# Cross-attention and mixture of experts: zero-padded context, stand-in tokens from one batch, one-hots summed in one instruction

## The chip, the cores and the metric

The kernel runs on one core of a Trainium2 chip, as one program of five engines (TensorE, VectorE, ScalarE, GpSimd and SyncE, which issues most of the DMAs). The metric is the time of one execution in device microseconds (us); lower is better.

## The reference, cut to what matters

A layer of cross-attention (32 batches of 256 tokens, width 256, 16 heads of 16; the context has 256 rows of width 192), then a mixture of 64 experts of which each token takes three. An expert keeps the first 128 tokens that choose it.

```python
x = x + xattn(layernorm(x), ctx)        # 32 x 256 x 256, ctx 32 x 256 x 192
#   q = x @ q_w + q_b; k, v = ctx @ kv_w + kv_b; softmax(q k / 4) v per head; @ proj_w + proj_b
def ffn(x):                             # x = layernorm of the above, T = 8192 tokens
    logits = xf @ gate_w + gate_b       # E = 64
    top_l, top_i = top_k(logits, 3)
    gates = softmax(top_l)
    pos = cumsum(one_hot) at the token's expert, minus 1
    valid = pos < 128
    buf[fe, pos] = xf[tok]              # dropped where pos >= 128
    h = gelu(buf @ w1 + b1)             # 64 experts, 256 -> 1024
    y = h @ w2 + b2                     # 1024 -> 256
    out[tok] += y[fe, pos] * gates * valid
x = x + ffn(layernorm(x))
```

## The kernel before, in words

**Two stages.** The first runs the 32 batches through attention, the gate and the routing tables. The second runs the 64 experts: it gathers each expert's 128 rows from DRAM, multiplies, and adds the results into the output with an indirect DMA. The change touches the first stage and the few instructions between the two.

**The pipeline of the first stage.** Every engine has a function `iteration`, which is one turn of the pipeline and has sixteen steps, s = 0 to 15, one per head. In iteration i the batches i to i-5 are worked on at once and are called b0, b1_, b2_, b3, b4 and b5: b0 is projected to q and k, b1_ gets the scores for the row maxima (L462, reduced on VectorE in L871) and its v, b2_ gets the scores with the maxima subtracted (L472), the exponentials (L757) and their product with v (L485), b3 is projected, added to x and normalised again, and b4 is routed. The first and last iterations are written out, 6 to 29 run in a loop. Each engine executes its instructions in the order in which they are written; semaphores hold it where it needs another engine's result.

**Products for q, k and v.** Operands are split into two parts so that a product is three passes for each half of the contraction (`product`, L498 to L504). For q both halves have 128 rows. The context is 192 wide, so for k and v the second half has 64 rows (`DC2`); the passes go 128, 128, 128, 64, 64, 64, twice for the two halves of the output. On L503 stands the matmul. The weights' parts `wk` and `wv` are made on VectorE before the first batch (L998, L1001), the context's parts `c_parts` on ScalarE and GpSimd in each iteration (L803, L1168).

**From k to the next scores.** The k product (s = 6) is rounded on ScalarE (L748), its remainder taken on VectorE (L863, s = 7, behind the maximum of head 7), split once more on GpSimd (L1097, L1099, s = 8), stored to `k_dram` by SyncE (L362), loaded from there in another layout into `k_stack` (L335, three DMAs), and used by the scores of the next iteration (L462, s = 0). q takes the same way, earlier.

**Routing.** For b4, logits (L875), the eight largest (L881), the negated largest (L888, `neg_top`, the bias of ScalarE's exponentials in L774), indices (L890), three one-hots per token (L900, `hot`), and their sum in two additions (L907, `hot01`, and L911, `hots`). Behind it VectorE multiplies the sum with the exponentials (L918, `kept`), and TensorE counts positions (L608, L609). A slot of an expert that no token fills must still name a distinct token whose gate is zero there. For that, four matmuls (L613, L614) give each token's number, plus 256 if it chose the expert, and VectorE takes the minimum of each half tile (L965, `free`), so that every batch offers four tokens per expert; between the stages L1022 to L1025 add the tile's base and L658 transposes.

Of the kernel before, what the change touches and what calls it, by code (L numbers as in the profile page):

```python
# [70 lines left out]
class Batch:  # L71


    def __init__(self, half, parity):
        self.half, self.parity = half, parity
        self.n = half * 2 + parity
        self.valid = not isinstance(self.n, int) or 0 <= self.n < NB
# [32 lines left out]
def build(nc, x, ctx, q_w, q_b, kv_w, kv_b, proj_w, proj_b, gate_w, gate_b, w1, b1, w2, b2, out):  # L110
# [3 lines left out]
    with ExitStack() as stack:  # L114
# [27 lines left out]
        tile_base = sb("tile_base", [P, TILES])  # L142
# [51 lines left out]
        hot01 = sb("hot01", [P, NT, E], BF16)  # L194
# [11 lines left out]
        free = sb("free", [E, TILES * 2])  # L206
        free_low = sb("free_low", [E, TILES])
        borrowed = sb("borrowed", [E, 2, TILES])
# [63 lines left out]
        top_f_s, hot_s, hot01_s, hots_s = sem("top_f_s"), sem("hot_s"), sem("hot01_s"), sem("hots_s")  # L272
        kept_s, zrec_s, pos_s = sem("kept_s"), sem("zrec_s"), sem("pos_s")
        slot_s, tok_s, tile_s = sem("slot_s"), sem("tok_s"), sem("tile_s")
        free_s, borrowed_s, borrowed_p = sem("free_s"), sem("borrowed_s"), sem("borrowed_p")
# [17 lines left out]
        POOL_CONST = 15  # L293
        W_CONST = 12
# [154 lines left out]
        def _(pe):  # L449
            mm, tr = nc.tensor.matmul, nc.tensor.transpose  # L450

            def iteration(pair, odd):
# [53 lines left out]
                def project(w, src, rows2, done):  # L506
                    for half in range(2):
                        last = product(wa_ps[:, half], w, src, rows2, slice(half * P, (half + 1) * P), slice(0, S))
                    last.then_inc(done, 1)

                for s in range(NH):
# [16 lines left out]
                    if s == 4 and b0.valid:  # L528
# [4 lines left out]
                        project(wq, x_parts, P, q_p)  # L533
# [6 lines left out]
                    if s == 6 and b0.valid:  # L540
# [3 lines left out]
                        project(wk, c_parts[b0.parity], DC2, k_p)  # L544
                    if s == 11 and b1_.valid:
                        wait(pe, neg2_s, b1_.n * 2 + 1)
                        for t in range(NT):
                            last = product(wa_ps[:, t], c_parts[b1_.parity], wv, DC2, slice(t * P, (t + 1) * P), slice(0, D))
# [52 lines left out]
                    if s == 10 and b4.valid:  # L601
# [9 lines left out]

                        for t in range(NT):
# [3 lines left out]
                    if s == 13 and b3.valid:  # L616
                        wait(pe, rx_s, b3.n * NT + NT)
                        if b4.valid:
                            wait(pe, pos_s, (b4.n + 1) * (NT * TOPK))
                            wait(pe, free_s, b4.n + 1)  # L620
# [36 lines left out]
            pe.wait_ge(borrowed_s, 3)  # L657
            tr(wa_ps[:, 0, 0:E], borrowed[:].rearrange("e h b -> e (h b)"), ident[0:E, 0:E]).then_inc(borrowed_p, 1)  # L658
# [56 lines left out]
            pe.wait_ge(free_s, NB)  # L715
# [125 lines left out]
        def _(dve):  # L841
            v = nc.vector

            def iteration(pair, odd):
# [20 lines left out]

                for s in range(NH):
                    if b1_.valid:
# [93 lines left out]
                    if s == 11 and b4.valid:  # L961

                        wait(dve, before_p, b4.n + 1)
                        wait(dve, free_s, b4.n)
                        v.tensor_reduce(free[:, bass.ts(b4.n, 2 * NT)], wd_ps[0:E, 1].rearrange("e (h t) -> e h t", t=P // 2),  # L965
                                        AX.X, ALU.min).then_inc(free_s, 1)
# [21 lines left out]
            for w, nat, first in ((wq, q_nat, 0), (wk, k_nat, 0), (wv, k_nat, D)):  # L988
                for c in range(2):
# [30 lines left out]
            dve.wait_ge(free_s, NB)  # L1020
            half = free[:].rearrange("e (b h) -> e h b", h=2)
# [251 lines left out]
```

## Time and profile before

| | us |
|---|---|
| median of 3 runs | 1388.33 |
| lowest and highest | 1387.42, 1396.23 |
| the profiled execution | 1387.57 |
| its span, first to last instruction | 1385.8 |

| engine | busy us | share of the span |
|---|---|---|
| TensorE, matmuls | 1286.9 | 93% |
| VectorE | 767.7 | 55% |
| GpSimd | 703.6 | 51% |
| ScalarE | 668.5 | 48% |

The mean granted clock of TensorE is 0.974 of full speed. The shares are means over two unlike stages, so times below are read within one stretch. A time line gives start and length of an instruction in us from the start of the span, and, in brackets, how long the engine stood before it and for whom. A matmul's length runs to its modelled end and overlaps the next one's, so what a matmul costs is read from one start to the next.

### The profile page before, as it was taken

The page shows a single profiled execution, that of the slowest core. Times are in us where ns is not written, and L with a number is a line of the kernel's source. Part 1 is how long each engine was busy: PE and PEld are TensorE (multiplying, and loading weights), DVE is VectorE, ACT ScalarE, POOL GpSimd, SP SyncE. Part 2 cuts the span into 40 slices and gives each one's busy share as a digit, 9 for nine tenths or more (in the row PEclk, how much of TensorE's full clock was granted, in tenths as well). Part 3 has the DMA queues.
Part 4 walks back from the last instruction along what each step waited for, and adds up shares of the span by engine and source line. Part 5 has one row for each costly group of instructions (what it writes and reads, how often), then busy time and mean ns, then how long its engine had stood idle before and what let it go on. Part 6 is the DMA issues. An engine that isn't in the chain of part 4 may idle for free. (4 is left out here: it accounts for less than half of the span.)

```text
span 1385.8 us, 34977 instructions
## 1 busy us (share of the span) xinstructions
PE 1286.9 (93%) x10319; PEld 1049.0 (76%) x10319; DVE 767.7 (55%) x2394; ACT 668.5 (48%) x1636; POOL 703.6 (51%) x1171
## 2 busy tenths in 40 slices
PE   3899999999999999999999985989999899898897
PEld 2567777777777777777777754888888788788887
DVE  3467988889898988989898853111111111111111
ACT  3256666676766666666666651222323222222231
POOL 4236565666656566665756443334443343333343
PEclk9799999999999999999999996999999999999999
DMA  4546555555646555564655463989999999989993
GB/s 124 128 114 163 148 156 144 163 156 150 165 132 164 146 158 150 154 166 138 163 145 146 126 234 131 305 291 305 334 322 314 304 295 324 298 289 296 290 321 70
DMA packets 221917, 281.48 MB, mean 203 GB/s; under 512 B 17200, under 2 KB 190896, under 8 KB 221872
## 3 DMA queue, kind: packets, MB, share of 16 engines
q1 hardware_dynamic: 209584, 262.04, 62.2%
q0 software_dynamic: 12288, 18.88, 6.4%
q8 instruction: 23, 0.38, 0.1%
q14 instruction: 22, 0.18, 0.0%
HBM read 227.90 MB, written 52.43 MB: 202 GB/s over the span
## 5 line engine op out<-in xcount | busy, mean ns | idle before, releaser
L871 DVE TENSOR_REDUCE mx<-sm_ps 128x2 f32<-128x512 f32 x512 | 341.5, 683 | 67.2 <-PE sm_ps L462 66.7
L757 ACT ACTIVATE prob<-st_ps 128x512 f32<-128x512 f32 x512 | 293.1, 594 | 51.8 <-PE st_ps L472 48.6
L1230 POOL DMA_INDIRECT out<-prob,idx_out x64 | 102.9, 1608 | 257.6 <-DMA out<-prob,idx_out 185.4
L462 PE MATMUL sm_ps<-k_stack,q_stack 96*128 96x256 bf16 x1024 | 202.3, 280 | 8.9 <-DMA k_stack<-k_dram 7.2
L472 PE MATMUL st_ps<-q_stack,k_stack 98*128 98x256 bf16 x1024 | 196.9, 274 | 0.7 <-ACT prob L757 0.5
L829 ACT ACTIVATE prob<-sm_ps,b1c 128x128 f32<-128x128 f32 x256 | 73.1, 369 | 186.5 <-PE sm_ps L677 186.4
L829 ACT ACTIVATE prob<-st_ps,b1c 128x128 f32<-128x128 f32 x256 | 73.2, 369 | 178.3 <-PE st_ps L677 178.3
L485 PE MATMUL av_ps<-prob,v_ones 128*32 128x256 f32 x2048 | 138.6, 389 | 0.0
L462 PEld LDWEIGHTS sm_ps<-k_stack,q_stack 96*128 96x128 bf16 x1024 | 85.7, 101 | 58.7 <-issue 30.1
L677 PEld LDWEIGHTS sm_ps<-prob,w1r 128*128 128x128 f32 x1024 | 121.0, 194 | 2.5 <-DVE prob L1044 0.9
L677 PE MATMUL sm_ps<-prob,w1r 128*128 128x128 f32 x1024 | 121.3, 277 | 0.5 <-DVE prob L1044 0.5
L689 PE MATMUL wd_ps<-w2r,prob 128*128 128x256 f32 x512 | 121.3, 392 | 0.0
L677 PEld LDWEIGHTS st_ps<-prob,w1r 128*128 128x128 f32 x1024 | 119.3, 192 | 2.4 <-DVE prob L1044 0.8
L677 PE MATMUL st_ps<-prob,w1r 128*128 128x128 f32 x1024 | 119.6, 275 | 0.5 <-DVE prob L1044 0.5
L689 PE MATMUL av_ps<-w2r,prob 128*128 128x256 f32 x512 | 117.8, 384 | 0.0
L472 PEld LDWEIGHTS st_ps<-q_stack,k_stack 98*128 98x128 bf16 x1024 | 99.8, 98 | 16.0 <-ACT prob L757 1.9
L689 PEld LDWEIGHTS wd_ps<-w2r,prob 128*128 128x128 f32 x512 | 98.1, 197 | 13.6
L689 PEld LDWEIGHTS av_ps<-w2r,prob 128*128 128x128 f32 x512 | 96.0, 192 | 12.5
L485 PEld LDWEIGHTS av_ps<-prob,v_ones 128*32 128x32 f32 x2048 | 53.8, 109 | 49.6 <-issue 22.0
L1097 POOL TENSOR_SCALAR q_parts<-left 128x512 bf16<-128x512 f32 x32 | 19.8, 619 | 135.6 <-DVE left L863 135.6
L1044 DVE COPY prob<-wa_ps 128x256 f32<-128x256 f32 x32 | 13.6, 425 | 116.6 <-PE wa_ps L666 116.6
L503 PE MATMUL wa_ps<-c_parts,wk 128*128 128x256 f32 (+1 forms) x384 | 73.5, 317 | 3.2 <-DVE left L863 3.2
(155 smaller groups left out, 2340.4 us busy)
## 6 DMA issues: line engine op xcount, KB each, us to landing
w1r<-in_L_ffn_w SPq DMA_DIRECT2D x64, 1024.0 KB, 7.3
w2r<-in_L_ffn_w SPq DMA_DIRECT2D x64, 1024.0 KB, 5.6
q_dram<-q_parts SPq DMA_DIRECT2D x32, 384.0 KB, 2.7
k_dram<-k_parts SPq DMA_DIRECT2D x32, 384.0 KB, 3.2
q_stack<-q_dram SPq DMA_DIRECT2D x64, 192.0 KB, 3.5
k_stack<-k_dram SPq DMA_DIRECT2D x64, 192.0 KB, 3.1
rows_dram<-rows SPq DMA_DIRECT2D x32, 320.0 KB, 2.3
xb<-in_x SPq DMA_DIRECT2D x32, 256.0 KB, 3.6
```

Of the source, the lines that this page charges most:

```text
L462: last = mm(sm_ps[h % 2][:, t], q_stack[p][0:ROWS, h, t * P:(t + 1) * P], k_stack[p][0:ROWS, h, :], start=True, stop=True)
L472: last = mm(st_ps[h % 2][:, c], k_stack[p][0:ROWS_M, h, c * P:(c + 1) * P], q_stack[p][0:ROWS_M, h, :], start=True, stop=True)
L485: last = mm(av_ps[32 * j:32 * (j + 1), quad % 2], v_ones[b.parity][:, c, 4 * quad + j, :], prob[quad % 2][:, j, c, :], start=(c == 0), sto ...
L503: last = mm(o, left[0:k, a, c, first], right[0:k, b, c, second], start=(i == 0), stop=(i == len(passes) - 1))
L677: last = mm(h_ps[p][j // 4][:].rearrange("p a t -> p (a t)")[:, (j % 4) * CAP:(j % 4 + 1) * CAP], w1r[r][:, c, j * P:(j + 1) * P], gxT[p][ ...
L689: last = mm(y_all[p], hT[p][:, j, :], w2r[r][:, j, :], start=(j == 0), stop=(j == NJ - 1))
L757: nc.scalar.activation(prob[quad % 2][:, s % 4], st_ps[s % 2][:], ACT.Exp, scale=float(HD) ** -0.5).then_inc(prob_s, 1)
L829: nc.scalar.activation(hT[p][:, j, :], h_ps[p][j // 4][:].rearrange("p a t -> p (a t)")[:, (j % 4) * CAP:(j % 4 + 1) * CAP], ACT.Gelu, bia ...
L871: v.tensor_reduce(mx[b1_.parity][:, :, s], sm_ps[s % 2][:], AX.X, ALU.max).then_inc(mx_s, 1)
L1044: v.tensor_copy(gxT[p].rearrange("p c t -> p (c t)"), gxT_all[p]).then_inc(gxT_s, 1)
L1097: g.tensor_scalar(parts[:, order[1]], left[:], 0.0, 1.0, ALU.add, ALU.mult).then_inc(done, 1)
L1230: g.indirect_dma_start(out_rows[:, :], bass.IndirectOffsetOnAxis(ap=idx_out[p][:], axis=0), y[p], None, compute_op=ALU.add).then_inc(y_out ...
```

## The change

1. **Padding.** `wk`, `wv` and both `c_parts` get zeros in rows 64 to 127 of the second half, once, before the first batch (a clear of a 64x256 piece and eight copies of it on VectorE). `product` then always uses 128 rows. TensorE waits for 21 instead of 12 of VectorE's preparations.
2. **Stand-in tokens.** The matmuls of L613 and L614 are issued for the first batch only. Their result, negated, is kept as `taken` (64 experts x 256 tokens). `nearest_free` runs once for each of the sixteen steps of iteration 33, the first with no maxima to take: the eight largest of `taken`, then these eight replaced by -1e9. The 128 tokens so found are the stand-ins. `free`, its minimum in every batch, and the additions between the stages go.
3. **One-hots.** `hots` is one `tensor_reduce` over a view of `hot` in which the three one-hots of a token are innermost.
4. **Negated logit.** `neg_top` moves from VectorE (s = 2) to GpSimd (s = 3).

```diff
-                def product(o, left, right, rows2, first, second):
+                def product(o, left, right, first, second):
                     passes = [(c, a, b) for c in range(2) for a, b in PART_PAIRS]
                     for i, (c, a, b) in enumerate(passes):
-                        k = rows2 if c else P
-                        last = mm(o, left[0:k, a, c, first], right[0:k, b, c, second], start=(i == 0), stop=(i == len(passes) - 1))
+                        last = mm(o, left[:, a, c, first], right[:, b, c, second], start=(i == 0), stop=(i == len(passes) - 1))
...
-                        for t in range(NT):
+                        for t in range(NT if b4.first else 0):
                             mm(wd_ps[0:E, 1, t * P:(t + 1) * P], hots[:, t, :], far[:], start=True, stop=False)
                             last = mm(wd_ps[0:E, 1, t * P:(t + 1) * P], ones[0:1, 0:E], iota[0:1, :], start=False, stop=True)
...
+                def nearest_free(r):
+                    wait(dve, nearest_s, 2 * r)
+                    wait(dve, taken_s, 2)
+                    v.max(nearest[:, 8 * r:8 * r + 8], taken[:].rearrange("e t p -> e (t p)")).then_inc(nearest_s, 1)
+                    wait(dve, nearest_s, 2 * r + 1)
+                    v.match_replace(taken[:].rearrange("e t p -> e (t p)"), nearest[:, 8 * r:8 * r + 8],
+                                    taken[:].rearrange("e t p -> e (t p)"), -1.0e9).then_inc(nearest_s, 1)
                 for s in range(NH):
+                    if b1_.ended:
+                        nearest_free(s)
...
-                        v.tensor_scalar(neg_top[:], top[:, :, 0], -1.0, None, ALU.mult).then_inc(neg_top_s, 1)
+                        settle(dve)
...
                         wait(dve, hot_s, b4.n + 1)
-                        v.tensor_tensor(hot01[:], hot[:, :, 0, :], hot[:, :, 1, :], ALU.add).then_inc(hot01_s, 1)
-                        wait(dve, hot01_s, b4.n + 1)
                         wait(dve, before_p, b4.n)
                         wait(dve, count_s, b4.n * NT)
-                        v.tensor_tensor(hots[:], hot01[:], hot[:, :, 2, :], ALU.add).then_inc(hots_s, 1)
+                        with nc.allow_low_precision("sums of three zeros and ones"):
+                            v.tensor_reduce(hots[:], hot[:].rearrange("p t k e -> p t e k"), AX.X, ALU.add).then_inc(hots_s, 1)
...
-                        v.tensor_reduce(free[:, bass.ts(b4.n, 2 * NT)], wd_ps[0:E, 1].rearrange("e (h t) -> e h t", t=P // 2),
-                                        AX.X, ALU.min).then_inc(free_s, 1)
+                        if b4.first:
+                            for t in range(NT):
+                                v.tensor_scalar(taken[:, t, :], wd_ps[0:E, 1, t * P:(t + 1) * P], -1.0, float(-t * P),
+                                                ALU.mult, ALU.add).then_inc(taken_s, 1)
...
+            v.memset(cT[DC2:P, 1, :], 0.0).then_inc(const_d, 1)
             for parts, src in chunks:
                 v.tensor_copy(parts[0], src).then_inc(const_d, 1)
-            dve.wait_ge(const_d, len(chunks))
+            dve.wait_ge(const_d, 1 + len(chunks))
+            for padded in (wk, wv, c_parts[0], c_parts[1]):
+                for a in range(2):
+                    v.tensor_copy(padded[DC2:P, a, 1, :], cT[DC2:P, 1, :]).then_inc(const_d, 1)
...
+                    if s == 3 and b4.valid:
+                        wait(pool, top_s, b4.n * NT + NT)
+                        wait(pool, expl_s, b4.n * NT)
+                        settle(pool)
+                        g.tensor_scalar(neg_top[:], top[:, :, 0], -1.0, 0.0, ALU.mult, ALU.add).then_inc(neg_top_s, 1)
```

Three places show what stands in a row now. On TensorE, in a steady iteration at s = 10, between the position counts (from `hots` and `count`) and the next head's scores (into `sm_ps`, `st_ps`), there stood before:

```order
L609 MATMUL wd_ps<-count,ones 128x64
L613 MATMUL wd_ps<-far,hots 64x128
L614 MATMUL wd_ps<-iota,ones 64x128
L613 MATMUL wd_ps<-far,hots 64x128
L614 MATMUL wd_ps<-iota,ones 64x128
L462 MATMUL sm_ps<-k_stack,q_stack 128x256 x2
```

and now:

```order
L607 MATMUL wd_ps<-hots,earlier 128x64
L608 MATMUL wd_ps<-count,ones 128x64
L462 MATMUL sm_ps<-k_stack,q_stack 128x256 x2
L472 MATMUL st_ps<-q_stack,k_stack 128x256 x2
L502 MATMUL wa_ps<-wv,c_parts 128x256 x12
```

The scores now stand right behind the counts (the counts of both kinds alternate ahead of them as before).

On GpSimd, at the head of a steady iteration, x's remainder (`x_parts`) was followed by the addition of the projection bias (`xr`) and q's split:

```order
L1168 TENSOR_TENSOR c_parts<-cT,c_parts 64x256
L1121 TENSOR_TENSOR x_parts<-xT,x_parts 128x512
L1124 TENSOR_TENSOR xr<-xr,pb 128x512
L1097 TENSOR_SCALAR q_parts<-left 128x512
L1099 TENSOR_TENSOR q_parts<-left,q_parts 128x512
```

and now it is:

```order
L1181 TENSOR_TENSOR c_parts<-cT,c_parts 64x256
L1129 TENSOR_TENSOR x_parts<-xT,x_parts 128x512
L1134 TENSOR_SCALAR neg_top<-top 128x2
L1137 TENSOR_TENSOR xr<-xr,pb 128x512
L1105 TENSOR_SCALAR q_parts<-left 128x512
```

The negation has come in between the two.

On VectorE, in iteration 33, where L867 is the maximum and L869 the replacement, the steps 4 to 8 were:

```order
L900 TENSOR_TENSOR hot<-top_f,iota 128x384
L907 TENSOR_TENSOR hot<-hot 128x128
L911 TENSOR_TENSOR hots<-hot 128x128
L918 ISA kept,zsum<-expl,hots 128x64
L918 ISA zsum 128x1
```

and their first part is now (step 4 to the product with the exponentials, `kept`):

```order
L867 MAX nearest<-taken 64x8
L869 MATCH_REPLACE taken<-nearest,taken 64x256
L908 TENSOR_TENSOR hot<-top_f,iota 128x384
L867 MAX nearest<-taken 64x8
L869 MATCH_REPLACE taken<-nearest,taken 64x256
L867 MAX nearest<-taken 64x8
L869 MATCH_REPLACE taken<-nearest,taken 64x256
L918 TENSOR_REDUCE hots<-hot 128x128
L925 ISA kept,zsum<-expl,hots 128x64
```

A round of the search stands ahead of each step's own work, and one reduction in place of the two additions.

## Rows read from the trace of the kernel before

**Rows 1.** Busy us, steady iteration: PE, PEld, DVE, ACT, POOL, clock, DMA share.
```profile
...
302.90:327.00 24.10, 24.10 (x224) 18.38 (x224) 21.28 (x66) 15.96 (x36) 14.94 (x27) 1.00 0.57 153
...
```

**Rows 2.** Time line of TensorE in that iteration: start, length, line, operation.
```profile
...
308.07 1.67 PE L503 MATMUL wa_ps<-x_parts,wq 128*128 128x256 f32 x12
309.59 0.39 PE L462 MATMUL sm_ps<-k_stack,q_stack 96*128 96x256 bf16 x2
...
311.94 2.25 PE L503 MATMUL wa_ps<-c_parts,wk 128*128 128x256 f32 x12
314.13 0.39 PE L462 MATMUL sm_ps<-k_stack,q_stack 96*128 96x256 bf16 x2
...
319.04 0.19 PE L609 MATMUL wd_ps<-count,ones 128*128 128x64 bf16 x1
...
319.85 0.39 PE L462 MATMUL sm_ps<-k_stack,q_stack 96*128 96x256 bf16 x2
...
```

**Rows 3.** The tile k_stack, 318.9 to 327.2 us: starts, then time to landing.
```profile
...
L462 PEld LDWEIGHTS sm_ps<-k_stack,q_stack x12: 95/98/153, 319.8 to 327.0; 96*128 96x128 bf16 x12
...
L335 SPq DMA_DIRECT2D k_stack<-k_dram x3: 315/416/428, 322.6 to 323.4; - x3
...
DMA to landing us min/median/max: 2.8/2.9/2.9
```

**Rows 4.** The same view, 729 to 736.7 us.
```profile
...
L462 PEld LDWEIGHTS sm_ps<-k_stack,q_stack x12: 95/98/153, 729.4 to 736.6; 96*128 96x128 bf16 x12
...
L335 SPq DMA_DIRECT2D k_stack<-k_dram x3: 314/415/421, 732.1 to 732.9; - x3
...
DMA to landing us min/median/max: 2.9/2.9/3.0
```

**Rows 5.** Time line of TensorE, the third iteration's first scores.
```profile
...
60.15 0.61 PE L462 MATMUL sm_ps<-k_stack,q_stack 96*128 96x256 bf16 x2 [0.82 <-DMA k_stack<-k_dram]
...
```

**Rows 6.** Time lines before the first batch: TensorE, then VectorE.
```profile
...
12.64 1.12 PE L526 MATMUL wa_ps<-ident,xn 128*128 128x128 f32 x4 [4.16 <-DVE wv L1001]
...
8.33 0.48 DVE L998 CAST wv<-prob 128x256 fp32r<-128x256 f32 x2
...
```

**Rows 7.** Time lines of GpSimd (one row) and VectorE around the one-hot sum.
```profile
...
312.60 1.16 POOL L1099 TENSOR_TENSOR q_parts<-left,q_parts 128x512 bf16<-128x512 f32 x1
...
312.73 1.11 DVE L907 TENSOR_TENSOR hot<-hot 128x128 bf16<-128x128 bf16 x1
...
314.13 0.23 DVE L918 CUSTOM_DVE_ANT_0 kept<-expl,hots 128x64 f32<-128x64 f32 x1
...
314.79 0.69 DVE L871 TENSOR_REDUCE mx<-sm_ps 128x2 f32<-128x512 f32 x1
315.40 0.87 DVE L863 SCALAR_TENSOR_TENSOR left<-wa_ps,kb,k_parts 128x256 f32<-128x256 f32 x2
...
```

**Rows 8.** Groups of instructions by line, shapes apart: VectorE's reductions.
```profile
...
L871 DVE TENSOR_REDUCE mx<-sm_ps 128x2 f32<-128x512 f32 x512 | 341.5, 683 | 67.2 <-PE sm_ps L462 66.7
...
L965 DVE TENSOR_REDUCE free<-wd_ps 64x256 f32 x24 | 9.7, 406 | 0.0
...
```

**Rows 9.** The same view: maximum and index search over 64 elements.
```profile
...
L890 DVE FIND_INDEX8 top_i<-top,logit 128x8 uint32<-128x64 f32 x64 | 13.0, 211 | 0.0
...
L881 DVE MAX8 top<-logit 128x8 f32<-128x64 f32 x64 | 11.1, 215 | 0.5 <-DVE logit L875 0.5
...
```

**Rows 10.** Busy time by stretches: iteration 33.
```profile
...
805.00:822.20 17.20, 15.34 (x151) 9.55 (x151) 8.48 (x41) 11.38 (x24) 6.29 (x14) 1.00 0.53 181
...
```

**Rows 11.** Time lines of VectorE and GpSimd: negated logit, bias addition.
```profile
...
307.66 0.16 DVE L888 TENSOR_SCALAR neg_top<-top 128x2 f32<-128x2 f32 x1
...
306.52 1.27 POOL L1124 TENSOR_TENSOR xr<-xr,pb 128x512 f32<-128x512 f32 x1
...
```

**Rows 12.** Time line of the last iteration, TensorE and VectorE.
```profile
...
844.91 0.24 PE L609 MATMUL wd_ps<-count,ones 128*128 128x64 bf16 x1
...
846.16 0.42 DVE L965 TENSOR_REDUCE free<-wd_ps 64x4 f32<-64x256 f32 x1 [1.19 <-PE wd_ps L614]
...
```

More of the change, by code:

```diff
@@ L76, in __init__ @@
         self.n = half * 2 + parity
-        self.valid = not isinstance(self.n, int) or 0 <= self.n < NB
+        fixed = isinstance(self.n, int)
+        self.valid = not fixed or 0 <= self.n < NB
+        self.first, self.ended = fixed and self.n == 0, fixed and self.n == NB
 def batch(pair, odd, lag):
@@ L204, in build @@
         tile_no = sb("tile_no", [P, NT])
-        free = sb("free", [E, TILES * 2])
-        free_low = sb("free_low", [E, TILES])
-        borrowed = sb("borrowed", [E, 2, TILES])
+        taken = sb("taken", [E, NT, P])
+        nearest = sb("nearest", [E, P])
+        borrowed = sb("borrowed", [E, P])
         slot_tok = sb("slot_tok", [P, E], U32)
@@ L292, in build @@
         N_CONST = 6
-        POOL_CONST = 15
-        W_CONST = 12
+        POOL_CONST = 13
+        W_CONST = 21
         DVE_CONST = W_CONST + 4
@@ L496, in max_rows, with project @@
                     last.then_inc(mxT_p, 1)
-                def product(o, left, right, rows2, first, second):
+                def product(o, left, right, first, second):
                     passes = [(c, a, b) for c in range(2) for a, b in PART_PAIRS]
                     for i, (c, a, b) in enumerate(passes):
-                        k = rows2 if c else P
-                        last = mm(o, left[0:k, a, c, first], right[0:k, b, c, second], start=(i == 0), stop=(i == len(passes) - 1))
+                        last = mm(o, left[:, a, c, first], right[:, b, c, second], start=(i == 0), stop=(i == len(passes) - 1))
                     return last
-                def project(w, src, rows2, done):
+                def project(w, src, done):
                     for half in range(2):
-                        last = product(wa_ps[:, half], w, src, rows2, slice(half * P, (half + 1) * P), slice(0, S))
+                        last = product(wa_ps[:, half], w, src, slice(half * P, (half + 1) * P), slice(0, S))
                     last.then_inc(done, 1)
@@ L547, in iteration @@
                         for t in range(NT):
-                            last = product(wa_ps[:, t], c_parts[b1_.parity], wv, DC2, slice(t * P, (t + 1) * P), slice(0, D))
+                            last = product(wa_ps[:, t], c_parts[b1_.parity], wv, slice(t * P, (t + 1) * P), slice(0, D))
                         last.then_inc(v_p, 1)
@@ L619, in iteration @@
                             wait(pe, pos_s, (b4.n + 1) * (NT * TOPK))
-                            wait(pe, free_s, b4.n + 1)
+                            wait(pe, taken_s, 2)
                         for t in range(NT):
@@ L656, in _ @@
             pe.wait_ge(neg2_s, NB * 2)
-            pe.wait_ge(borrowed_s, 3)
-            tr(wa_ps[:, 0, 0:E], borrowed[:].rearrange("e h b -> e (h b)"), ident[0:E, 0:E]).then_inc(borrowed_p, 1)
+            pe.wait_ge(borrowed_s, 1)
+            tr(wa_ps[:, 0, 0:E], borrowed[:], ident[0:E, 0:E]).then_inc(borrowed_p, 1)
             def expert_turn(use, r):
@@ L1017, in _ @@
             ramp_down(iteration)
-            dve.wait_ge(free_s, NB)
-            half = free[:].rearrange("e (b h) -> e h b", h=2)
-            v.tensor_tensor(borrowed[:, 0, :], half[:, 1, :], tile_base[0:E, :], ALU.add).then_inc(borrowed_s, 1)
-            v.tensor_tensor(free_low[:], half[:, 0, :], half[:, 1, :], ALU.min).then_inc(borrowed_s, 1)
-            dve.wait_ge(borrowed_s, 2)
-            v.tensor_tensor(borrowed[:, 1, :], free_low[:], tile_base[0:E, :], ALU.add).then_inc(borrowed_s, 1)
+            dve.wait_ge(nearest_s, 2 * NH)
+            v.tensor_scalar(borrowed[:], nearest[:], -1.0, float(P), ALU.mult, ALU.add).then_inc(borrowed_s, 1)
             dve.wait_ge(tab_p, NB + 1)
```

16 lines of the change are left out of this document (5 added, 11 removed).

## The prediction

> **What bounds the kernel now.** I read the busy time by stretches first. One steady iteration, one batch through the pipeline, takes 24.1 us, TensorE is busy for all of it, VectorE for 21.3 [rows 1]. The 32 batches end near 805 us, and the experts behind them, which the change does not touch, take over a third of the span. So the question is what a shorter TensorE program is worth per batch, and how far it can shrink before another wait takes its place.
>
> The second view is the time line of TensorE in that iteration [rows 2]. The product for q has twelve matmuls, all 128 rows deep, and takes 308.07 to 309.59, 1.52 us. The product for k has twelve matmuls of the same width, six of them 64 rows deep, and takes 311.94 to 314.13, 2.19 us. So each of its four changes between 128 and 64 rows costs about 0.17 us. The same is seen behind the position counts: the last of those starts at 319.04, the next head's scores at 319.85, and the four small matmuls that find unassigned tokens (64 columns, alternately 128 rows and 1 row) fill the 0.75 us between, 0.03 of it the count's own.
>
> The third view is the one that decides: when the next batch's k lands. Its last load is issued at 323.4 and lands 2.8 to 2.9 us later, at 326.2; the scores that need it load their weights at 327.0 [rows 3]. In the iteration that ends at 736.6 the issue is at 732.9 and the landing at 735.9 [rows 4]. Worked out so for the 26 periods that end with iterations 5 to 30, the landing is 0.4 to 0.9 us early (one of 0.1), 0.6 in the mean. In iteration 2 it is already late: at 60.15 TensorE stands 0.82 us for it [rows 5]. So TensorE is the bound by only 0.6 us a batch, and behind it stands a loop: scores, k product, ScalarE and VectorE, GpSimd's split, the store to DRAM, the load back, next scores.
>
> **The padding.** Six changes of depth for k become none, likewise for v (the same pattern): 2.19 - 1.52 = 0.67 us less each. It costs VectorE a clear of 64x256 and eight copies of that size before the first batch. A copy of that kind comes every 0.24 us [rows 6], so nine of them are about 2.1 us. TensorE's first transposes stand 4.16 us for the weight splits on VectorE [rows 6], so this is all on the path: +2.1, less 0.7 for the first k product: **+1.4**. There is a counter-rule. These rows show the row depth costing time. The Trainium skill (TensorE: Matmul & The Clock Gate, "LDWEIGHTS (loading the stationary operand)") says that a load of 32 rows takes as long as one of 128; by that alone the padding is worth nothing, which is a rival below. The skill also says that a change of tiling mode drains the engine (TensorEngine Tiling (Array Packing), "Key Properties"), and with that the rows agree.
>
> **The stand-in search.** Four matmuls go from every batch but the first: 0.75 us of TensorE, and VectorE's minimum of 0.41 [rows 8]. With the padding TensorE loses 2 x 0.67 + 0.75 = 2.1 us a batch. What comes instead is sixteen rounds of a maximum and a replacement over 256 elements on VectorE, one ahead of each step of the iteration behind the last scores (number 33). The trace has no replacement and no maximum of that length. For 64 elements the maximum takes 0.215 and the index search 0.211 [rows 9]. VectorE's reduction takes 0.683 for 512 and 0.406 for 256 [rows 8], 1.08 ns an element; with 192 more elements each pass is about 0.42, and with 0.1 assumed for the load of the eight values and the waits a round is 0.95 and all are 15.2 us. In that iteration VectorE is busy 8.5 of 17.2 us [rows 10], so 8.7 are free and **+6.5** is not covered, because everything behind (normalised rows, logits of the next iteration) goes through VectorE. Bounds: rounds at the prices of 64 elements (0.53) vanish in the free time, 0; passes four times as long as those of 64 (1.8) give +20. I take the slope, since both reductions have it.
>
> **The one-hot sum.** The first of the two adds takes 1.11 us, from 312.73; GpSimd's subtraction runs from 312.60 to 313.76, and the add ends 0.08 behind it [rows 7]. The reduction that replaces both adds reads 384 elements, 0.55 by the slope above, and would be done at 313.28 instead of 314.10. But the next instruction, the product with the exponentials, has two inputs in SBUF like the add, so I let it be held in its place, until 0.08 behind GpSimd: 313.84, as if it (0.23 long) had begun at 313.69 and not at 314.13. So the maximum of head 7 begins at 314.35 instead of 314.79, and k's remainder 0.44 earlier too; the scores for that maximum are ready before, thanks to the padding. Bounds: if the sum is held as well, 0.26; if neither is held, 0.86, since the scores end at 313.86 by then. The Trainium skill (SBUF — State Buffer, "Who interferes with whom") says that VectorE contends with GpSimd when it has two SBUF inputs and that a `tensor_reduce` never does; the held add agrees, and by the rule 0.44 stands and 0.26 falls out.
>
> **The negated logit.** GpSimd does it behind its x remainder, which ends when the next addition begins at 306.52; VectorE did it at 307.66 [rows 11]. So ScalarE has it earlier, and what queues behind it on GpSimd (the addition of the projection bias, then 4 us of waiting for q's remainder) has room: 0.
>
> **The sum.** TensorE could gain 2.1 a batch, but k's loop is 24.1 - 0.6 = 23.5 us long and gets only 0.44 shorter, to 23.1: k's store, loads and landing all move by 0.44, while the scores would be ready 2.1 earlier. So 1.0 is gained per period and TensorE then stands about 1 us for k's load at the head of each batch. Against the profiled time of 1387.57 us (span 1385.8): start +1.4; three periods of iterations 1 to 3, which stand for k already, 0.7 each, -2.1; 26 periods, -26.0; the two periods of iterations 30 and 31, where the slack is smaller, -1.2; iteration 32, without a k product, -1.3; the search +6.5; in the last iteration the four small matmuls and the minimum stand on the path, the counts' last start being 844.91 and the minimum's 846.16 [rows 12]: -1.3. Together -24.0, 1363.6; the median of the runs lies 0.8 above the profiled one: **1364**.
>
> **The rivals.**
> - TensorE stays the bound, because k's loop shortens with it. All 2.1 would come: 28 us more, 1336. For it: TensorE is busy throughout now. Against: no edit shortens k's path by more than 0.86. Chance 0.05.
> - Neither instruction is held by GpSimd: 0.86 in place of 0.44, 26 x 0.42 = 11 more, 1353. Chance 0.11.
> - The padding is worth nothing. Then TensorE gains 0.75 a batch, k's loop still allows it, 26 x 0.75 = 19.5, less 0.6 and 0.75 in iterations 31 and 32, +2.1 at the start, +6.5 and -1.3 at the end: 1375. Against: 1.52 beside 2.19. Chance 0.06.
> - The search costs its upper bound: 13.5 more, 1378. Chance 0.11.
> - Slower: the sum reads its three terms 64 elements apart, and no row has a reduction with such steps. It stands inside k's loop. Let it take 2.2 us: done at 314.93, k's remainder is 0.8 later than now and not 0.44 earlier, the period is 23.5 + 0.8 = 24.3, +0.2 each, and with the search (+6.5) and the rest near 0 the time is about 1400. It decides from 1.8 us, where the sum of all is zero: 4.8 ns an element against 1.08 in the rows. Chance 0.05.
>
> **How the numbers follow.** The forecast has 0.62, with its own range of 1357 to 1373 (0.26 to 0.55 of shift, a round of 0.75 to 1.2 us). To leave out no more than 2 in 10 the range takes in the two rivals beside it: 1350 to 1380. A measurement of this kernel can tell about 1%, 14 us, from no change: under 1374.4 lie most of the forecast, the first two rivals and a small part of the others, 0.79; within 1% 0.16; slower 0.05.
>
> **What would show it.** In the changed profile: products for k and v 1.5 us each; nothing between counts and scores; TensorE idle ahead of the first head's scores by about 1 us with k's load as the cause, and an iteration of 23.1; the sum at 0.5 to 0.6 us, not stretched under GpSimd's subtraction, and the next product stretched; the search about 15 us in iteration 33 with the logits behind it some 6 us late. It is wrong if k's load is not what TensorE stands for, or if a loop over GpSimd (rows, x, x parts, which by the same reckoning has 0.9 us to spare) comes first.

## The result and the profile after

The changed kernel takes 1366.9 us (median of 6 runs, 1363.27 to 1373.93), the kernel before 1390.51 in the same session (6 runs, 1387.42 to 1396.23): a ratio of 0.984, 95% interval 0.980 to 0.988. Forecast were 1364 and a gain of 24; the medians differ by 23.6.

The profiled execution of the changed kernel took 1373.93 us, the longest of the six, and its span of 1372.2 is only 13.6 shorter than that of before. So the span is not what to read. In the two traces the first expert's transposes begin at 855.1 us before and at 829.9 now: the batches gained 25.3. From there to the end it takes 530.7 us before and 542.4 now, in code that the change does not touch. In the profiled executions of the fourteen kernels below this stretch takes anything from 524.5 to 547.5, so I compare kernels by three things: the ratio of medians, the period of the batches (first scores of iteration 30 less those of iteration 4, divided by 26) and the start of the first expert's transposes.

The period went from 24.10 to 23.11 us. The busy time of one steady iteration, to set beside [rows 1] (PE, PEld, DVE, ACT, POOL, clock, DMA share):

```profile
293.97:317.09 23.12, 22.49 (x219) 17.42 (x219) 20.25 (x63) 15.96 (x35) 15.31 (x28) 1.00 0.59 161
```

TensorE is no longer busy throughout. Its time line in that iteration, beside [rows 2]: the products for q and k are now equally long, and the next scores begin 0.02 behind the last count. Late in the iteration it stands for GpSimd's normalised rows, and at the head of the next batch for k's load.

```profile
299.13 1.67 PE L502 MATMUL wa_ps<-x_parts,wq 128*128 128x256 f32 x12
300.65 0.39 PE L462 MATMUL sm_ps<-k_stack,q_stack 96*128 96x256 bf16 x2
...
303.00 1.66 PE L502 MATMUL wa_ps<-c_parts,wk 128*128 128x256 f32 x12
304.51 0.40 PE L462 MATMUL sm_ps<-k_stack,q_stack 96*128 96x256 bf16 x2
...
309.43 0.19 PE L608 MATMUL wd_ps<-count,ones 128*128 128x64 bf16 x1
309.45 0.38 PE L462 MATMUL sm_ps<-k_stack,q_stack 96*128 96x256 bf16 x2
...
313.76 0.63 PE L621 MATMUL wd_ps<-ident,rows 128*128 128x128 f32 x4 [0.18 <-POOL rows L1121]
...
317.00 0.39 PE L462 MATMUL sm_ps<-k_stack,q_stack 96*128 96x256 bf16 x2 [0.45 <-DMA k_stack<-k_dram]
```

Of the whole pipeline (30 to 840 us) the list of TensorE's waits begins with k's load (total us, times, longest):

```profile
PE sm_ps L462 <- DMA k_stack<-k_dram: 27.1, 31, 4.0
```

Before, it was 7.2 us in 5 times over the same stretch. On VectorE and GpSimd (its row is the second), the answer to [rows 7]:

```profile
303.79 0.55 DVE L918 TENSOR_REDUCE hots<-hot 128x128 bf16<-128x384 bf16 x1
303.66 1.16 POOL L1107 TENSOR_TENSOR q_parts<-left,q_parts 128x512 bf16<-128x512 f32 x1
304.37 0.53 DVE L925 CUSTOM_DVE_ANT_0 kept<-expl,hots 128x64 f32<-128x64 f32 x1
305.30 0.69 DVE L879 TENSOR_REDUCE mx<-sm_ps 128x2 f32<-128x512 f32 x1
305.91 0.87 DVE L860 SCALAR_TENSOR_TENSOR left<-wa_ps,kb,k_parts 128x256 f32<-128x256 f32 x2
```

The reduction runs its 0.55 us through GpSimd's subtraction, and the product behind it is held instead, 0.53 for 0.23, as forecast. Counted from the first scores of the batch, k's remainder begins at 12.03 us (305.91 less 293.88), where it was 12.50 before (315.40 less 302.90).

**The end.** The search, by line and shape (busy, mean ns):

```profile
L867 DVE MAX8 nearest<-taken 64x8 f32<-64x256 f32 x16 | 6.6, 411 | 0.2
L869 DVE MATCH_REPLACE8 taken<-nearest,taken 64x256 f32<-64x256 f32 x16 | 6.4, 401 | 0.0
...
L869 DVE MATCH_VALUE_LOAD taken<-nearest,taken 64x8 f32 x16 | 1.3, 83 | 0.6
```

With the gaps a round is about 1.0 us. The last three additions of the gate bias to the logits lie 16.99 and 19.25 us apart before, 21.13 and 17.20 now: 4.1 us lost, 2.05 of it won back one iteration later.

### The profile page after: what moved, and what is told of

It reads as the page before. It is cut to its first block and busy times, and to the rows that moved or that the text cites. A ratio compares the mean times of both kernels' runs of the same rounds, so it can differ in the third digit from the quotient of the medians.

```text
span 1372.2 us, 34774 instructions
## 1 busy us (share of the span) xinstructions
PE 1235.8 (90%) x10195; PEld 1023.6 (75%) x10195; DVE 753.6 (55%) x2355; ACT 667.6 (49%) x1636; POOL 714.3 (52%) x1201
## 5 line engine op out<-in xcount | busy, mean ns | idle before, releaser
L462 PEld LDWEIGHTS sm_ps<-k_stack,q_stack 96*128 96x128 bf16 x1024 | 81.6, 99 | 81.8 <-issue 45.1
L687 PE MATMUL av_ps<-w2r,prob 128*128 128x256 f32 x512 | 122.4, 394 | 0.0
L687 PEld LDWEIGHTS av_ps<-w2r,prob 128*128 128x128 f32 x512 | 99.0, 198 | 14.3
L1052 DVE COPY prob<-wa_ps 128x256 f32<-128x256 f32 x32 | 13.6, 425 | 117.6 <-PE wa_ps L664 117.6
L1052 DVE COPY prob<-tab_bank 128x256 f32<-128x256 f32 x32 | 13.6, 425 | 114.3 <-PE tab_bank L664 114.3
```

The source lines that it names most:

```text
L462: last = mm(sm_ps[h % 2][:, t], q_stack[p][0:ROWS, h, t * P:(t + 1) * P], k_stack[p][0:ROWS, h, :], start=True, stop=True)
L687: last = mm(y_all[p], hT[p][:, j, :], w2r[r][:, j, :], start=(j == 0), stop=(j == NJ - 1))
L1052: v.tensor_copy(gxT[p].rearrange("p c t -> p (c t)"), gxT_all[p]).then_inc(gxT_s, 1)
```

## Where the time went, against the sum

| stretch | forecast | measured |
|---|---|---|
| to the first scores of iteration 2 (1.4 less one period's 0.7) | +0.7 | +0.9 |
| two periods, to those of iteration 4 | -1.4 | -2.1 |
| 26 periods, to those of iteration 30 | -26.0 | -25.9 |
| from there to the first logits behind the last scores | -2.5 | +0.1 |
| the search, to the last logits | +6.5 | +2.1 |
| from there to the first expert's transposes | -1.3 | -0.4 |
| all | -24.0 | -25.3 |

Three terms of the end missed, and nearly cancel: the search gives half of its price back, and iterations 30 to 32 and the last one gave almost nothing. That the sum of the ends is near the forecast is luck. Of the three loads of k that iteration 31 stands for, the last landed 4.4 us after its issue instead of 2.9. The tile k_stack (the loaded k) in the changed kernel, 727 to 733.4 us (issues, then time to landing):

```profile
L335 SPq DMA_DIRECT2D k_stack<-k_dram x3: 308/415/423, 728.3 to 729.1; - x3
...
DMA to landing us min/median/max: 3.0/3.1/4.4
```

TensorE stood 1.84 and then 1.54 us for k, and behind the second stand the granted clock was 0.58 for 4 us, against 1.00 later in that iteration: mostly the lower of the two levels, 1.2 GHz. The same two matmuls take 0.61 there, on TensorE's time line, and 0.38 otherwise:

```profile
756.84 0.61 PE L462 MATMUL sm_ps<-k_stack,q_stack 96*128 96x256 bf16 x2 [1.54 <-DMA k_stack<-k_dram]
```

The busy time of that stretch and of a later one (the clock is the third number from the end):

```profile
756.80:760.80 4.00, 3.96 (x28) 2.06 (x29) 1.81 (x5) 1.19 (x2) 1.29 (x2) 0.58 0.93 221
770.00:774.00 4.00, 4.00 (x47) 3.20 (x43) 3.86 (x22) 2.76 (x6) 1.47 (x4) 1.00 0.48 125
```

In the last iteration VectorE's positions follow the counts 1.3 us sooner, but the table's matmuls then wait for GpSimd's products with the token numbers, so 0.5 us is left behind the counts where 1.3 was expected:

```profile
823.21 0.80 PE L566 MATMUL tab_bank<-hot_tok,hot_slot 128*128 128x128 bf16 x6 [2.87 <-POOL hot_tok L1171]
```

One of these products takes 1.24 us from 821.42 instead of 0.42, while VectorE's two-input comparison for the slots (`hot_slot`) runs from 821.36 to 822.32.

So the 26 periods carry the result, and the experiments ask why they are 23.11 us.

## The experiments

Theory K is the prediction's: the period is the slower of TensorE's program and k's loop. All runs in one table (ratio to the kernel before, run beside them):

| kernel | ratio, 95% interval | period, us | first expert's transposes, us |
|---|---|---|---|
| before | | 24.10 | 855.1 |
| pad_only | 1.0045 (1.001 to 1.008) | 24.30 | 859.0 |
| sum_only | 1.002 (0.999 to 1.005) | 24.10 | 852.7 |
| two_adds | 0.994 (0.992 to 0.997) | 23.65 | 847.5 |
| neg_back | 0.992 (0.989 to 0.994) | 23.62 | 843.9 |
| rows64 | 0.990 (0.987 to 0.994) | 23.46 | 836.2 |
| changed kernel | 0.984 (0.980 to 0.988) | 23.11 | 829.9 |
| spread | 0.982 (0.976 to 0.988) | 23.18 | 826.2 |
| far_all | 0.981 (0.977 to 0.985) | 23.14 | 826.5 |
| xn_first | 0.978 (0.976 to 0.981) | 23.05 | 819.6 |
| kept_late | 0.976 (0.971 to 0.981) | 22.81 | 813.2 |
| neg1_early | 0.975 (0.971 to 0.979) | 22.68 | 813.6 |
| both | 0.973 (0.969 to 0.978) | 22.78 | 813.0 |
| xr_late | 0.969 (0.964 to 0.974) | 22.52 | 805.6 |

**two_adds: the reduction undone.**

```diff
-v.tensor_reduce(hots[:], hot[:].rearrange("p t k e -> p t e k"), AX.X, ALU.add)
+v.tensor_tensor(hot01[:], hot[:, :, 0, :], hot[:, :, 1, :], ALU.add)
...
+v.tensor_tensor(hots[:], hot01[:], hot[:, :, 2, :], ALU.add)
```

> The changed kernel with one part undone: the two adds stand again where the one-hot reduction was. Theory K (the batch period is k's loop: k product, maximum of head 7, k's remainder on VectorE, split, store, load, next scores): the maximum of head 7 and k's remainder come 0.44 us later again, so each of some 28 periods goes from 23.1 to about 23.5 us, +12 us, 1379; TensorE then stands about 1.1 us instead of 0.7 for k's load at the head of each batch. Rival T (the gain is TensorE's shorter program, and the reduction is beside the path): period 23.1, time as the changed kernel's, 1367, within 3 us.

The period is 23.65, +0.54: theory K, a little over its number. The stand for k did not grow as expected (13.0 us in 23 batches from 150 to 680 us, against 12.3 in the changed kernel). A part of the delay is met earlier: TensorE's transposes of the maxima at s = 8 write into the buffer that k's remainder is read from, so they wait for it. They begin 0.49 us behind the projection's last matmul (mean, 150 to 680 us), against 0.22 in the changed kernel. Rival T falls: TensorE's matmuls are the same in both.

**rows64: the padding undone** (matmuls over 64 rows in the second half, no clear and no copies).

```diff
-last = mm(o, left[:, a, c, first], right[:, b, c, second], ...)
+k = rows2 if c else P
+last = mm(o, left[0:k, a, c, first], right[0:k, b, c, second], ...)
```

> The changed kernel without the padding: the products for k and v again with 64 rows in half of their matmuls. TensorE gets 1.34 us a batch back (22.0 to 23.35 us by its program). Theory K: the k product ends 0.67 later, the next scores and ScalarE's first part of k with it, so k's remainder begins at about 306.3 instead of 305.9 in the iteration that begins at 293.9: periods of 23.4 to 23.5, +8 to +11 us, less 1.4 at the start: 1374 to 1377. Rival T (TensorE's program is worth its length): +1.34 in each of 28 periods, +36, 1403. Rival N (the padding is worth nothing): 1366.

The period is 23.46, the number expected: of the 1.34 us that the padding takes from TensorE's program 0.35 were worth something here. From 150 to 680 us TensorE stands for k only twice, by the list of its waits:

```profile
PE sm_ps L462 <- DMA k_stack<-k_dram: 1.1, 2, 0.7
```

So TensorE's program is the bound in this one, at 23.4, and not the later k by which the number had been worked out. Less the 1.34 for the padding that makes 22.1 us for the changed kernel's program, close to the 22.0 of the prediction.

**far_all: the search undone** (the four small matmuls and the minimum for every batch, `free` and `tile_base` as before).

```diff
-for t in range(NT if b4.first else 0):
+for t in range(NT):
...
```

> The changed kernel without the search: the four small matmuls and VectorE's minimum for every batch again, the padding, the reduction and the negation on GpSimd kept. TensorE's program is 0.75 us longer, 22.8 a batch, still under k's loop of 23.1. Theory K: the period stays at 23.1, the sixteen rounds behind the last scores (2 us at the end, net) go, and 1 us of the last iteration comes back: 1366, within 3 us of the changed kernel. Rival T: +0.75 in each of 28 periods, less 1: +20, 1387.

The period is 23.14, the changed kernel's, with 0.75 us more on TensorE in every batch; its stands for k fall to 4.2 us in 150 to 680 us. The experts begin 3.3 us earlier. So the change's second part bought nothing in the periods and costs 3.3 us at the end; the ratios (0.981 and 0.984, their intervals overlap) do not contradict.

**neg1_early: k's loop shortened at another place,** on SP's queue (the edit without its conditions).

```diff
+load_neg(b1_, 0, (0,))
 store_parts(b0, k_dram, k_parts, k1_s, kp_s, k_out)
 load_q(b0, 0)
-load_neg(b1_, 0)
+load_neg(b1_, 0, (1,))
 load_k(b0, 0)
```

> The changed kernel with one DMA issue moved on SP's queue: the first of the two loads of negated maxima (row 96 of q's stack) is issued ahead of k's store, where SP waits for GpSimd, and not between q's loads and k's. In the changed kernel's trace k's store has landed at 312.23 while SP issues the two loads until 312.9, and k's first load is issued at 313.08. Theory K: k's loads are issued 0.7 us earlier, the period goes from 23.1 to 22.4, and 27 periods give -19 us: 1348. Rival T (TensorE's program or another wait, over GpSimd's rows or VectorE, holds the 23.1): within 4 us of the changed kernel, 1363 to 1371.

SP's queue in the changed kernel, then in this one (each from k's store to k's loads):

```profile
309.05 0.37 SPq L362 DMA_DIRECT2D k_dram<-k_parts  x1
309.78 1.44 SPq L335 DMA_DIRECT2D q_stack<-q_dram  x3
311.43 1.45 SPq L351 DMA_DIRECT2D q_stack<-neg  x2
313.08 1.25 SPq L335 DMA_DIRECT2D k_stack<-k_dram  x3
```

```profile
302.64 0.37 SPq L363 DMA_DIRECT2D k_dram<-k_parts  x1
303.37 1.44 SPq L335 DMA_DIRECT2D q_stack<-q_dram  x3
304.93 0.66 SPq L352 DMA_DIRECT2D q_stack<-neg  x1
305.89 1.25 SPq L335 DMA_DIRECT2D k_stack<-k_dram  x3
```

From store to first load it is 3.25 instead of 4.03 us. The period fell to 22.68, by 0.43 and not 0.7: the mechanism is K's, the size is not. From 150 to 680 us TensorE stands only once for k, so something else comes first now (see kept_late and xr_late).

**sum_only and pad_only: single parts on the kernel before.**

> The kernel before with one part of the change alone: the reduction in place of the two adds. Theory K (the slower of TensorE's program and k's loop sets the period): TensorE's program stays at 24.1 us a batch, so the period stays 24.1; k lands some 0.5 us earlier, which only widens its lead on the scores from 0.6 to about 1.1 us. Only the few periods of the ramps that already stand for k gain: -2 us, 1386 to 1388 beside 1388.5. Rival S (the reduction is worth its 0.54 a period wherever it stands, as taking it out of the changed kernel cost 14 us): -14, 1374.

As K said: period 24.10, and a time ratio of 1.002 with 1 inside its interval. The reduction is worth 0.54 us a period inside the changed kernel and nothing outside it.

**neg_back: the negated logit back on VectorE.** The prediction had cost this move at nothing.

```diff
+v.tensor_scalar(neg_top[:], top[:, :, 0], -1.0, None, ALU.mult)
 v.max_index(top_i[:, t, :], top[:, t, :], logit[:, t, :])
...
-g.tensor_scalar(neg_top[:], top[:, :, 0], -1.0, 0.0, ALU.mult, ALU.add)
```

> The changed kernel with the negated top logit back on VectorE, ahead of the index search. It takes 0.15 us there, and in the changed kernel's trace VectorE stands 0.19 us for ScalarE ahead of q's remainder, behind it in the same iteration. If that stand absorbs it, k's loop and the period stay (23.1), first expert's transposes at 829 to 831, time 1367. Rival: the 0.15 is passed on to k's remainder and to every period, +4 us, 1371.

Neither: the period rose by 0.51, the time by some 10 us. The reason is in the length of that one instruction (min/median/max ns, 150 to 680 us) in the kernel before, here, and in pad_only:

```profile
L888 DVE TENSOR_SCALAR neg_top<-top x22: 153/159/163, 162.7 to 669.1; 128x2 f32<-128x2 f32 x22
```

```profile
L896 DVE TENSOR_SCALAR neg_top<-top x22: 146/823/1065, 161.1 to 658.1; 128x2 f32<-128x2 f32 x22
```

```profile
L887 DVE TENSOR_SCALAR neg_top<-top x22: 372/1086/1274, 161.0 to 672.4; 128x2 f32<-128x2 f32 x22
```

Two numbers a row, and it takes up to 1.27 us. I then expected that both holds together would eat the padding:

> The kernel before with the padding alone: TensorE's program 22.8 us a batch, two adds, negation on VectorE, the four small matmuls for every batch. Theory H (holds by GpSimd add up once TensorE's program is short): from the changed kernel the period rose by 0.54 with the two adds and by 0.51 with the negation on VectorE, which GpSimd's addition of the projection bias then held for 0.82 us instead of 0.16; both together make k's loop 23.1 + 1.05 = 24.15 and the padding alone gives next to nothing, period 24.0 to 24.15, first expert's transposes at 852 to 856, 1388. Rival L (k's loop is what it was in the kernel before, where k landed 0.6 ahead of its scores at 24.1): period 23.5, 27 periods give -16, transposes at 839, 1373.

Theory H, and more than it said: with the padding alone TensorE's program is 1.34 us shorter and the period is 24.30, 0.20 longer than before; the time is not shorter (1.0045). One batch of pad_only, TensorE's first scores, GpSimd's addition of the projection bias, and VectorE's negation:

```profile
302.42 0.39 PE L462 MATMUL sm_ps<-k_stack,q_stack 96*128 96x256 bf16 x2 [0.45 <-DMA k_stack<-k_dram]
306.90 1.27 POOL L1127 TENSOR_TENSOR xr<-xr,pb 128x512 f32<-128x512 f32 x1
307.26 0.94 DVE L887 TENSOR_SCALAR neg_top<-top 128x2 f32<-128x2 f32 x1
```

The negation ends at 308.20, 0.03 behind the addition. In the kernel before [rows 11] the addition began 3.62 us behind the first scores, and the negation came to its very end; here it begins 4.48 behind them, because GpSimd's chain did not get shorter with TensorE's, and the negation falls into it.

**spread: the search in VectorE's idle time.**

```diff
-if b1_.ended:
-    nearest_free(s)
...
+SEARCH = {(0, 0): range(0, 1), (0, 1): range(1, 4), (0, 2): range(4, 7),
+          (1, 0): range(7, 9), (1, 1): range(9, 12), (1, 2): range(12, 16)}
```

> The changed kernel with the sixteen rounds of the search moved: not one ahead of each step of iteration 33, but 1, 3 and 3 in three places of iteration 33 where VectorE stood idle before, and 2, 3 and 4 in the same places of iteration 34. If the rounds (1.03 us each in the changed kernel) lengthen the end because they stand ahead of work that is on the path, the last logits come 3 to 4 us earlier, the first expert's transposes at about 826.5 instead of 829.9, and the time is 1363. Rival: the end waits for something else, for TensorE at its lower clock or GpSimd's rows, and nothing comes back, 1367. The period of the batches stays 23.1 in both.

The last logits lie 16.32 and 18.98 us apart instead of 21.13 and 17.20, 3.0 less; the experts begin 3.7 us earlier, where far_all has them. In the ratio that is within the interval. By the experts' start the search costs nothing where VectorE stands idle.

**both, kept_late, xn_first, xr_late: what comes after k's load.**

> The rounds of the search moved as in the run before, and the first load of negated maxima ahead of k's store. Theory K: the two add, since one acts in the steady periods and the other behind them: period 22.65 to 22.7, first expert's transposes at 810 (813.6 with the early load alone), 1352. Rival: the end is set by something else, 1355.

The two parts together: the experts begin at 813.0, against 813.6 with the early load alone. The search's 3 us came back at the end, but the ramp and the periods (22.78) were slower by as much in this execution. Unclear, then, in the total; its interval and that of neg1_early overlap almost wholly.

> The kernel of the run before with k's remainder moved ahead of the product with the exponentials on VectorE; the product of the gates on GpSimd and the store of the rows follow k's. In the trace with the early load k's remainder begins at 299.51, though ScalarE's part of k would let it begin 0.35 earlier, and TensorE's program is 22.0 us. Theory K: k's loop shortens by 0.35, period 22.3, 27 periods give -10: first expert's transposes at 800, 1342. Rival G (a loop over GpSimd, rows and normalised x, which TensorE waits 0.1 to 0.2 us for in that trace, is next and as long): period 22.6 or more, within 3 us of the run before, 1352.

(Its edit: k's remainder stands ahead of `kept` and `zrec` at s = 7; on GpSimd the product with `zrec` goes behind k's split, on SP the rows' store behind k's loads.) k is out of the way: its last load is issued at 308.7 and lands 3.1 to 3.2 us later, and the scores come at 312.4 (the tile k_stack, 305 to 312.45 us):

```profile
L467 PEld LDWEIGHTS sm_ps<-k_stack,q_stack x12: 95/98/153, 305.4 to 312.4; 96*128 96x128 bf16 x12
...
L337 SPq DMA_DIRECT2D k_stack<-k_dram x3: 308/414/422, 307.8 to 308.7; - x3
...
DMA to landing us min/median/max: 3.1/3.2/3.2
```

From 150 to 680 us only one stand for k is left in the list of TensorE's waits:

```profile
PE wd_ps L626 <- POOL rows L1135: 1.8, 10, 0.2
PE sm_ps L467 <- DMA k_stack<-k_dram: 0.6, 1, 0.6
```

Yet the period is 22.81, nearly every one of them 22.76 to 22.80. Rival G's number, then, but the rows do not show its cause. The engine that loads TensorE's weights stands for VectorE's row maxima twice a batch here, and once in xr_late below (150 to 680 us, first here, then there):

```profile
PEld sm_ps L467 <- DVE mx L887: 11.2, 47, 0.4
```

```profile
PEld sm_ps L467 <- DVE mx L887: 6.1, 23, 0.3
```

The second stand is behind the position counts. VectorE's maximum ends at 282.56 and the scores begin at 282.62, though the last count began at 282.34:

```profile
282.34 0.19 PE L613 MATMUL wd_ps<-count,ones 128*128 128x64 bf16 x1
282.62 0.39 PE L467 MATMUL sm_ps<-k_stack,q_stack 96*128 96x256 bf16 x2
281.88 0.68 DVE L887 TENSOR_REDUCE mx<-sm_ps 128x2 f32<-128x512 f32 x1
```

In xr_late the same scores begin 0.03 behind the last count. These 0.25 us are nearly all of the 0.29 by which the periods of the two kernels differ. The new order has a part in it: VectorE now stands 0.45 us for head 7's scores, and `kept` and `zrec`, which used to fill that time, follow k's remainder.

> The kernel with k's remainder ahead of the product, with GpSimd's normalisation of the next x moved ahead of that of the rows. In that kernel's trace k's load lands 0.45 us ahead of its scores and the period is 22.77, though TensorE's program is shorter; GpSimd stands 2.35 us ahead of the rows, and TensorE waits for the rows (0.18) and for the normalised x (0.28). If GpSimd's loop holds the period, the x wait goes: 22.5 us, 27 periods give -5 to -7, first expert's transposes at 806 to 808. Rival: rows come later by the 0.2 us that the x takes beyond the idle time, and their wait grows by as much as the other falls: 22.75, 813.

Worse than its rival even, 23.05. With x first the rows come later: from 150 to 680 us TensorE's wait for them grew to 13.0 us, 0.57 a batch. VectorE's maxima are late as in kept_late (10.8 us, 46 times).

```profile
PE wd_ps L626 <- POOL rows L1135: 13.0, 23, 0.6
```

> The kernel with the early load of negated maxima and the moved search, and one wait more: GpSimd begins its addition of the projection bias only when VectorE's conversion of the expert numbers is done. In that kernel's trace the conversion takes 0.57 us instead of 0.15, and ends with GpSimd's addition. Theory H: the conversion is 0.15 again, q's and k's remainders come 0.2 to 0.4 us earlier, the period goes from 22.7 to 22.4, 27 periods give -6 to -8, first expert's transposes at 806, 1346. Rival G (GpSimd's rows and x, which held 22.77 when k was out of the way, or a new hold by the addition in its later place): 22.7 or more, 813, 1353 or slower.

```diff
 if s == 4 and b3.valid:
+    if b4.valid:
+        wait(pool, top_f_s, b4.n + 1)
     wait(pool, xr_in[b3.parity], (b3.half + 1) * DMA)
```

Theory H: the conversion of the expert numbers is free of the hold, and a wait added to GpSimd makes the period shorter, 22.52. Its length in the kernel "both", then here (min/median/max ns, 150 to 680 us):

```profile
L911 DVE CAST top_f<-top_i x23: 152/574/744, 157.0 to 659.1; 128x16 f32<-128x16 uint32 x23
```

```profile
L911 DVE CAST top_f<-top_i x24: 151/152/154, 155.7 to 674.0; 128x16 f32<-128x16 uint32 x24
```

The conversions of neg1_early take 0.57 as well, against 0.15 in the changed kernel, so 0.16 of the 0.3 that its period lacked (22.68 against 22.4) is likely this hold. What is left, 22.52, is TensorE's program of 22.1 and two short stands: in one steady batch 0.25 ahead of GpSimd's rows and 0.15 for a maximum of VectorE. xr_late is the fastest: 1343.64 us (6 runs, 1338.31 to 1350.45), beside 1387.75 for the kernel before, ratio 0.969 (0.964 to 0.974).

## Why the prediction was right, and where it was wrong

- **The bound.** Right. k's load lands last at the head of the batch: undoing the reduction lengthens the period, 0.75 us more on TensorE (far_all) do not, and an earlier load (neg1_early) shortens it. TensorE stands 0.5 us per steady period for it (12.3 in 23), not 1.0. Its own program is no longer than forecast, about 22.1 (rows64). In the iteration shown above the rest is two short stands behind the k product: 0.25 ahead of the transposes of GpSimd's rows (from 312.51 to 313.76 the products with v take 1.25; in rows64 they take 1.00) and 0.15 for VectorE's maximum (from 311.60 to 311.97 one head's scores take 0.37 instead of 0.22). They come while k is on its way and cost the period nothing.
- **The padding.** 1.5 us for k and v, as forecast, and the rival that it is worth nothing falls, inside the whole change. The rows also show that it is the change of depth that costs and not the depth: in the k product before, matmuls of either depth begin 0.12 us apart, and 0.21 to 0.22 on both sides of a change. Inside the product there are three changes and one more to the scores behind it; the "six" of the prediction is a slip that enters no sum. The start was not as forecast: the first scores of iteration 1 came 0.5 later (37.06 against 36.58), not 1.4, and the next two periods lost another 0.6 where 0.7 each had been forecast as gained; the third gained 2.3.
- **The one-hot sum.** Length, no hold on itself, hold on the next product: all as forecast. Worth 0.54 when taken out, forecast 0.44.
- **The negated logit: the step that failed.** "So ScalarE has it earlier, and what queues behind it on GpSimd [...] has room: 0." I asked what the move costs and not what it saves. Left on VectorE it takes 0.8 to 1.1 us instead of 0.16, once TensorE's program is shorter. It is worth 0.51 a period.
- **"k's loop is 24.1 - 0.6 = 23.5 us long".** This holds only for the kernel before, in which the negation just escapes the addition. With the padding alone the loop is 24.30; the reduction and the move together take 1.19 off it, to 23.11. I had 23.5 less 0.44, 23.06. The period came out right by luck: two omissions of opposite sign, the new hold and its removal, cancel.
- **The search.** Its round was 1.0 us (0.95 forecast), but the 6.5 that I let pass uncovered were 2.1 by the last logits: 4.1 in its own iteration, of which 2.05 came back in the next. Compared with doing it the old way it costs 3.3. The two small stretches, iterations 30 to 32 (-2.5 forecast) and the last (-1.3), were worth +0.1 and -0.4. In the first a late load and the lower clock stand, in the last GpSimd's products with the token numbers; how much of the miss each explains was not tried.
- **The rivals.** "TensorE stays the bound" falls (far_all), and so do the slow sum (0.55 us) and the search at its upper bound (1.0 us a round); "neither is held" falls with the product's 0.53. A loop over GpSimd with 0.9 to spare was named as what could come first. With k out of the way 22.8 was reached, 1.3 below the old period; xr_late ran at 22.5 with the rows and x in the same order on GpSimd, so it was not that order. By the rows of kept_late it was VectorE's row maxima. No run changed that alone.

## What to carry to other kernels

When two loops are within a few per cent of each other, the parts of a change are not worth a sum: here the padding alone, and the sum alone, gave nothing, and each is worth 0.35 to 0.54 us a period beside the others. Before costing a shorter engine at its gain, look at which instructions of the other engines will then overlap that did not before; a small VectorE operation next to a long one of GpSimd is the first to check, by its minimum and maximum length. And ask of each moved instruction what it would have cost where it stood, in the new timing.

## What the runs showed of the hardware

- An instruction of VectorE with one input of two elements a row (the negation) is held until GpSimd's two-input addition ends: 1.09 us in the median of pad_only for 0.16, while the addition keeps its 1.27. So is the conversion of 16 elements (0.57 for 0.15). I had looked only at two-input work. The Trainium skill (SBUF — State Buffer, "Who interferes with whom") names `cast` and `tensor_scalar` among those that can take VectorE's second, shared pair of ports, and says that whoever is first has it for its whole length; these rows agree, and so does the reduction's unchanged 0.55, which by the same section never contends.
- The experts' stretch, the same instructions behind the batches, took 524.5 to 547.5 us in the profiled executions of the fourteen kernels. That is as large as the whole effect of this change, so one execution's span tells little here. What makes the difference was not tried. Its data are not quite the same either: the four kernels with the old stand-in tokens took 524.5 to 533.5, the ten with the new ones 527.0 to 547.5. Whether the new tokens make it longer, one execution of each does not tell.
- A change of row depth between 64 and 128 costs TensorE about 0.2 us (0.1 on either side of it), as the products for k show (2.19 from its first matmul to the next scores before, 1.51 now); a replacement of eight values over 256 elements takes 0.40, a maximum of eight 0.41.
- Why the one load of k behind the steady loop landed 1.5 us late in the changed kernel stays open.
